# One Perceiver layer: cross-attention with seven key units ahead of the transposes, self-attention weighing four tiles at once

## What was changed

In `attend`, the scores of batch b+1 are made at the end of batch b, ahead of the rows product; seven key units stand before the transposes and one between transposes and scores. The factors are turned into spare columns of the score banks. Key 257 is widened by VectorE to 32 columns a head group and transposed once; its parts take 128 partitions. ScalarE's second output copy moves to the next batch. In `self_attend` the loop is written out, `weigh` runs once for four tiles, each in a column quarter of its own, and two of the four placing copies go from VectorE to GpSimd. The core of the diff:

```diff
 # attend, TensorE
 def one(i, k):
-    pe.wait_ge(q_lo, 2 * i + k + 1)
-    for g in range(HG):                          # scores of this batch
-        ...
-        done.then_inc(scores_ready, 1)
-    if within(i, k - 1):
-        pe.wait_ge(out_copied, CC * (2 * i + k))
-    turn_factors(2 * i + k + 1, [k_rstd[:, t, :] for t in range(ST)])
+    turn_factors(i, k)
     if within(i, k + 1):
         keys(i, k + 1, range(0, 1))
+    if within(i, k - 1):
+        pe.wait_ge(out_copied, CC * b)
     ...                                          # spread matmuls
-        keys(i, k + 1, range(1, 5))
+        keys(i, k + 1, range(1, FIRST))          # FIRST = 7
     ...                                          # transposes of the probabilities
-    for g in range(HG):
-        done = pe.transpose(ps_scores[0][0:LAST, g * P:(g + 1) * P],
-                            probs[:, g, L:S].to_broadcast([P, LAST]), ident[:, :])
-    done.then_inc(probs_turned, 1)
+    pe.wait_ge(last_widened, b + 1)
     if within(i, k + 1):
-        keys(i, k + 1, range(5, UNITS))
-    pe.wait_ge(probs_lo, 3 * (2 * i + k) + 3)
+        pe.wait_ge(keys_squared, unit(i, k + 1, (FIRST - 1) // 2 * 2 + 1))
+    pe.transpose(ps_keys[0][:, 0:P], last_wide[:, :],
+                 ident[:, :]).then_inc(last_prob_turned, 1)
+    if within(i, k + 1):
+        keys(i, k + 1, range(FIRST, UNITS))
+        scores(i, k + 1)
+    pe.wait_ge(probs_lo, ST * b + ST)
+    pe.wait_ge(parts_made, HG * b + HG)
 # attend, ScalarE
 def one(i, k):
+    if within(i, k - 1):
+        out_copy(i, k - 1, 1)
     ...
-    squares(i, k + 1, range(1, 2))
+    squares(i, k + 1, range(1, 3))
     for g in range(HG):
         ...                                      # exponentials
-        if g == 1:
-            squares(i, k + 1, range(2, 3))
-    squares(i, k + 1, range(3, 5))
+        if g >= 1:
+            squares(i, k + 1, range(2 + g, 3 + g))
+    squares(i, k + 1, range(6, FIRST))
     ...
 # attend, VectorE
 def one(i, k):
-    rows_high(i, k)
     ...                                          # turned_parts, low half
+    rows_high(i, k)
     ...
-    sums(i, k + 1, range(1, 2))
+    sums(i, k + 1, range(1, 3))
     ...                                          # shares, probabilities
-    sums(i, k + 1, range(2, 5))
+    dve.tensor_copy(last_wide[:, :].rearrange("p (g q) -> p g q", g=HG),
+                    probs[:, :, L:S].to_broadcast([P, HG, Q])).then_inc(last_widened, 1)
+    sums(i, k + 1, range(3, FIRST))
     ...                                          # probs_hl, low half
-    dve.tensor_tensor(prob_parts[2 * Q:LAST, :], ps_scores[0][2 * Q:LAST, :],
-                      prob_parts[2 * Q:LAST, :].bitcast(F32), ALU.subtract).then_inc(probs_lo, 1)
-    sums(i, k + 1, range(5, UNITS))
+    last_parts(i, k)                             # four of 32 partitions x 128
+    sums(i, k + 1, range(FIRST, UNITS))
 # self_attend, TensorE
-def weigh(i, k, t, half):
-    ...
-    for h in range(half * H // 2, (half + 1) * H // 2):
-        done = pe.matmul(ps_o[quadrant((T * k + t) % 4), h // 4 % 2, h % 4 * P:(h % 4 + 1) * P],
-                         v_sb[k % 2][:, t, h * D:(h + 1) * D], own[t][:, h, :],
-                         start=True, stop=True)
+def weigh(group, quarter):
+    ...
+    for h in range(4):
+        head = 4 * quarter + h
+        for i in range(TOGETHER):                # TOGETHER = 4
+            v = v_sb[(T * group + i // T) % 4]
+            done = pe.matmul(ps_o[quarter % 2][quadrant(i), h * P:(h + 1) * P],
+                             v[:, i % T, head * D:(head + 1) * D], own[i][:, head, :],
+                             start=True, stop=True)
```

More of the change, by code:

```diff
@@ L517, in attend @@
     UNITS = ST * KN
-    LAST = 2 * Q + 1
+    SPARE = SP2
+    ROLES = 3
+    FIRST = 7
     wk_rows, wv_rows = [w.rearrange("(c p) (j n) -> j p c n", p=P, n=BANK) for w in (wk, wv)]
@@ L535, in attend @@
         rows_in = [mem.sbuf(f"rows_in{i}", [P, ST, C]) for i in range(2)]
-        row_in = [mem.sbuf(f"row_in{i}", [LAST, C]) for i in range(2)]
+        row_in = [mem.sbuf(f"row_in{i}", [P, C]) for i in range(2)]
         rows_hl = mem.pair("rows", [P, ST, C])
-        row_parts = mem.sbuf("row_parts", [LAST, C], F32R)
+        row_parts = mem.sbuf("row_parts", [P, C], F32R)
         q_in = [mem.sbuf(f"q_in{i}", [P, CC, H * Q]) for i in range(2)]
@@ L556, in attend @@
         probs_hl = mem.pair("probs", [P, ST, H * Q])
-        prob_parts = mem.sbuf("prob_parts", [LAST, H * Q], F32R)
+        prob_parts = mem.sbuf("prob_parts", [P, H * Q], F32R)
+        last_wide = mem.sbuf("last_wide", [P, HG * Q])
+        last_signed = mem.sbuf("last_signed", [P, P], F32R)
+        roles = mem.sbuf("roles", [P, ROLES])
+        row_sign = mem.sbuf("row_sign", [P, 2])
+        prob_sign = mem.sbuf("prob_sign", [P, 2])
+        spread_f32 = mem.sbuf("spread_f32", [P, HG, P])
+        spread = mem.sbuf("spread", [P, HG, P], F32R)
+        turned_parts = mem.sbuf("turned_parts", [P, L], F32R)
         places = places_in(room)
@@ L591, in attend @@
         keys_root = mem.sem("keys_root")
+        roles_drawn = mem.sem("roles_drawn")
+        roles_half = mem.sem("roles_half")
+        roles_made = mem.sem("roles_made")
+        parts_cleared = mem.sem("parts_cleared")
+        turned = mem.sem("turned")
         spread_filled = mem.sem("spread_filled")
         spread_made = mem.sem("spread_made")
-        turned = mem.sem("turned")
         turned_hi = mem.sem("turned_hi")
@@ L600, in attend @@
         factor_out = mem.sem("factor_out")
+        last_widened = mem.sem("last_widened")
+        last_prob_turned = mem.sem("last_prob_turned")
+        last_prob_signed = mem.sem("last_prob_signed")
+        parts_made = mem.sem("parts_made")
         factor_last = mem.sem("factor_last")
@@ L715, in last_keys, with turn_factors @@
                     done.then_inc(keys_ready, 1)
[L717 to L720, removed]
+                def turn_factors(i, k):
+                    b = 2 * i + k
+                    pe.wait_ge(keys_root, ST * b + ST + 1)
+                    for t in range(ST):
+                        done = pe.transpose(ps_scores[0:H, t, SPARE:SPARE + P], k_rstd[:, t, :], ident[:, :])
                     done.then_inc(turned, 1)
@@ L733, in keys, with scores @@
                         done.then_inc(keys_ready, 1)
-                def one(i, k):
+                def scores(i, k):
                     pe.wait_ge(q_lo, 2 * i + k + 1)
@@ L739, in one @@
                             done = three_products(
-                                pe, ps_scores[g][:, 0:SP2], [w[:, c, g * P:(g + 1) * P] for w in q_hl],
+                                pe, ps_scores[:, g, 0:SP2], [w[:, c, g * P:(g + 1) * P] for w in q_hl],
                                 [w[:, c, :] for w in ctx_t_hl[k % 2]], c == 0, c == CC - 1)
                         done.then_inc(scores_ready, 1)
-                    if within(i, k - 1):
-                        pe.wait_ge(out_copied, CC * (2 * i + k))
-                    turn_factors(2 * i + k + 1, [k_rstd[:, t, :] for t in range(ST)])
+                def one(i, k):
+                    b = 2 * i + k
+                    turn_factors(i, k)
                     if within(i, k + 1):
                         keys(i, k + 1, range(0, 1))
-                    pe.wait_ge(turned_lo, 2 * i + k + 2)
+                    if within(i, k - 1):
+                        pe.wait_ge(out_copied, CC * b)
+                    pe.wait_ge(turned_lo, b + 2)
                     for g in range(HG):
@@ L784, in _ @@
                 keys(0, 0, range(UNITS))
-                turn_factors(0, [last_rstd[:, :]])
+                pe.wait_ge(keys_root, 1)
+                pe.transpose(ps_scores[0:H, HG - 1, SPARE:SPARE + P], last_rstd[:, :],
+                             ident[:, :]).then_inc(turned, 1)
                 pe.wait_ge(spread_made, 1)
@@ L792, in _ @@
                 pe.wait_ge(last_kept, 1)
+                scores(0, 0)
                 by_pairs(pe, one, 1)
@@ L807, in squares, with out_copy @@
                             square(unit(i, k, u), u % 2, False)
[L809 to L812, removed]
-                def one(i, k):
-                    turned_high(2 * i + k + 1, L)
+                def out_copy(i, k, c):
+                    if c == 0 and within(i, k - 2):
+                        act.wait_ge(stored[k % 2], 16 * (i + k // 2))
+                    act.wait_ge(out_ready, CC * (2 * i + k) + c + 1)
+                    act.activation(out_sb[k % 2][:, c, :], ps_turn[c][:, :], ACT.Copy).then_inc(out_copied, 1)
+                def one(i, k):
+                    b = 2 * i + k
+                    if within(i, k - 1):
+                        out_copy(i, k - 1, 1)
+                    act.wait_ge(turned, b + 2)
+                    act.activation(turned_parts[0:H, :].rearrange("h (t p) -> h t p", t=ST),
```

(225 more changed lines are left out.)

241 lines of the change are left out of this document (102 added, 139 removed).

## The computation

```python
x = x + xattn(layernorm(x), ctx)     # 64 batches, 32 queries, 257 keys, 16 heads of 128
x = x + attn(layernorm(x))           # 64 batches, 32 tokens, 16 heads of 32
x = x + ffn(layernorm(x))            # 8 experts, the best 2 of each token

# xattn: q = rmsnorm(x @ Wq), k = rmsnorm(ctx @ Wk), v = ctx @ Wv
scores = einsum('bhqd,bkhd->bhqk', q, k) / sqrt(128)
out = einsum('bhqk,bkhd->bqhd', softmax(scores), v) @ Wo
# attn: q, k, v = x @ Wqkv.T
out = softmax(q @ k.T / sqrt(32)) @ v      # then the projection
```

## The kernel as it stood

| | |
|---|---|
| median of 3 runs | 2589.96 us (2589.66 to 2590.01) |
| the profiled execution: its time | 2588.24 us |
| its span | 2586.5 us |
| TensorE busy | 2435.8 us (94%) |
| VectorE busy | 1599.5 us (62%) |
| ScalarE busy | 1203.0 us (47%) |
| GpSimd busy | 1077.3 us (42%) |
| mean granted TensorE clock | 0.969 |

### One profiled run, no edit

One profiled execution on the slowest core, in us unless ns is written; L12 is line 12 of the kernel. 1 busy time (PEld: TensorE's weight loads), 2 busy tenths in 40 slices (PEclk: granted clock), 3 DMA queues, 4 the chain that ended last, 5 costly groups with the idle time before them and its releaser, 6 DMA issues. The chain is left out here.

```text
span 2586.5 us, 43851 instructions
## 1 busy us (share of the span) xinstructions
PE 2435.8 (94%) x14003; PEld 2060.7 (80%) x14003; DVE 1599.5 (62%) x3764; ACT 1203.0 (47%) x2314; POOL 1077.3 (42%) x926
## 2 busy tenths in 40 slices
PE   7999969999999999999999999799998999768997
PEld 5888858888888888888888888688887888557896
DVE  6555546666666666666666666654445565575774
ACT  4333325555555555555555555543332444314664
POOL 3444435555555555555555555300000000023775
PEclk9999989999999999999999999899998999877998
DMA  4343342222222222222222222475541000453665
GB/s 154 115 122 117 110 148 70 77 73 73 84 86 73 73 73 92 79 73 73 82 89 73 73 73 91 124 200 146 137 107 49 1 1 1 159 187 66 114 115 82
DMA packets 211267, 241.74 MB, mean 93 GB/s; under 512 B 10560, under 2 KB 161280, under 8 KB 209920
## 3 DMA queue, kind: packets, MB, share of 16 engines
q1 hardware_dynamic: 200896, 216.73, 26.7%
q0 software_dynamic: 10304, 24.12, 5.4%
HBM read 152.74 MB, written 88.08 MB: 93 GB/s over the span
## 5 line engine op out<-in xcount | busy, mean ns | idle before, releaser
L801 ACT ACTIVATE a_k_sq<-a_ps_keys 128x512 f32<-128x512 f32 x516 | 306.2, 593 | 326.9 <-PE a_ps_keys L23 221.2
L21 PE MATMUL a_ps_keys<-a_wk_hi,a_ctx_t_hi 128*128 128x512 f32 x1024 | 422.6, 413 | 3.8 <-ACT a_k_sq L801 3.8
L23 PE MATMUL a_ps_keys<-a_wk_hi,a_ctx_t_lo 128*128 128x512 f32 x1024 | 405.0, 395 | 0.0
L22 PE MATMUL a_ps_keys<-a_wk_lo,a_ctx_t_hi 128*128 128x512 f32 x1024 | 404.2, 395 | 0.0
L868 DVE TENSOR_REDUCE a_k_ms<-a_k_sq 128x4 f32<-128x512 f32 x512 | 344.1, 682 | 80.2 <-ACT a_k_sq L801 61.0
L1002 POOL TENSOR_TENSOR a_k_rstd<-a_k_var,all_minus_half 128x16 f32<-128x16 f32 x128 | 372.7, 2912 | 14.5 <-PE a_ps_turn L720 4.1
L21 PEld LDWEIGHTS a_ps_keys<-a_wk_hi,a_ctx_t_hi 128*128 128x128 f32 x1024 | 192.9, 188 | 51.0 <-issue 4.1
L23 PEld LDWEIGHTS a_ps_keys<-a_wk_hi,a_ctx_t_lo 128*128 128x128 f32 x1024 | 192.9, 188 | 46.2
L22 PEld LDWEIGHTS a_ps_keys<-a_wk_lo,a_ctx_t_hi 128*128 128x128 f32 x1024 | 193.9, 189 | 37.0
L982 POOL TENSOR_TENSOR a_q_lo<-a_q_in,a_q_hi 128x1024 fp32r<-128x1024 f32 x64 | 160.7, 2511 | 117.5 <-DVE a_q_hi L906 117.5
L998 POOL TENSOR_TENSOR a_k_var<-a_k_ms,all_eps 128x16 f32<-128x16 f32 x128 | 27.5, 215 | 415.0 <-DVE a_k_ms L868 415.0
(11 more groups left out here) (301 smaller groups left out, 6838.4 us busy)
## 6 DMA issues: line engine op xcount, KB each, us to landing
scores_scratch<-q_staged SPq DMA_DIRECT2D x64, 512.0 KB, 4.1
a_q_in<-scores_scratch SPq DMA_DIRECT2D x64, 512.0 KB, 4.1
values_scratch<-kept_x_res SPq DMA_DIRECT2D x64, 512.0 KB, 2.9
ahead_u_in<-values_scratch SPq DMA_DIRECT2D x64, 512.0 KB, 5.2
a_ctx_t_in<-in_ctx_t SPq DMA_DIRECT2D x64, 258.0 KB, 4.2
a_rows_in<-in_ctx_rows SPq DMA_DIRECT2D x64, 256.0 KB
all_raw<-in_experts SPq DMA_DIRECT2D x8, 1473.5 KB, 7.0
q_x_in<-in_x SPq DMA_DIRECT2D x8, 512.0 KB, 5.6
```

What stands on the lines that cost most here:

```text
L21: pe.matmul(out, left_hi, right_hi, start=first, stop=False)
L22: pe.matmul(out, left_hi, right_lo, start=False, stop=False)
L23: return pe.matmul(out, left_lo, right_hi, start=False, stop=last)
L801: act.activation(k_sq[place][:, :], ps_keys[place][:, :], ACT.Square, scale=float(P) ** -0.5).then_inc(keys_squared, 1)
```

## Forecast, written ahead of the run

The prediction took TensorE to bound the cross-attention loop and keep nearly busy in self-attention: 2590 us before, plus 90 us of waits, minus 36 us in self-attention, gives 2644 us, range 2585 to 2690 us.

## Timing with the edit

Change in run time: +4.4%.

| | before | after |
|---|---|---|
| median | 2589.99 us (2589.66 to 2593.65, 4 runs) | 2702.69 us (2701.29 to 2707.68, 4 runs) |
| the profiled execution: its time | 2588.24 us | 2701.29 us |
| its span | 2586.5 us | 2699.3 us |
| one cross-attention batch, mean of 63 | 20.08 us | 22.52 us |
| first self-attention scores to last weighing matmul | 229.1 us | 184.1 us |

The ratio is 1.0435, with a 95% interval of 1.0417 to 1.0453: slower by 113 us. A batch is the time between two turnings of the factors: the first of them stands at 388.6 us in both traces, that of the last batch at 1653.9 us before and at 1807.6 us after. By the starts of the first self-attention scores, 1985.4 us before and 2143.6 us after, the cross-attention and what hangs on it lost 158 us; from there to the last weighing matmul 45 us came back. 158 - 45 = 113.

The account below looks back on a forecast made before the run.

Parts of the forecast that it names:

- The direction and the mechanism: Cross-attention: slower, chance 0.77, because TensorE's gapless matmul chain must newly wait for key unit 6 squared, late by VectorE's order.
- the saving of three transposes: Cross-attention, TensorE: four transposes of the last key become one, taking off 0.3 to 0.5 us a batch.
- The size of the wait: Cross-attention, TensorE: a wait of about 1.7 us, net 1.4 us over 63 batches, or +90 us.
- the price of the row operations: Cross-attention, VectorE: the row casts take 1.1 us and can begin only once the rows matmuls end.
- the square that it read as waiting 1.59 us already before: Cross-attention: square 6, said to have waited 1.59 us for VectorE already in the kernel before.
- The place of the wait: Cross-attention, TensorE: at the one transpose of the last key, wanted at 12.1 us, with square 6 ending at 13.7 us.
- The saving in self-attention: Self-attention weighing matmuls, four side by side: 36 us counted of 47 us, from 65.7 us against 18.9 us for scores.
- the last block: Self-attention: the part where TensorE is not busy nearly throughout, so 36 us of the 47 us were counted.
- The strongest way to the other side: Cross-attention: VectorE's sums in time, no wait; 0.3 us a batch and 36 us come off, 2535 us; faster given 0.2.

## Review

### Why the prediction was wrong

**The main cause.** The change is slower by 113 us because VectorE's work of a cross-attention batch comes 2.3 us later: the three row operations now stand behind the turning of the factors, ahead of the scaling and the sums, and one of them ran beside a GpSimd operation and took 1.62 us. The keys of a batch come in eight units, 0 to 7, and each is squared by ScalarE and summed by VectorE. The sums hold the squares, the squares hold the two key banks, and TensorE, which had no gap before, stops in every batch. With GpSimd's operation moved away the kernel took 2625.1 us; with the three VectorE operations moved behind the first sums too, 2566.7 us; the change took 2702.7 us. These two moves give back 136 of the 159 us that the cross-attention lost.

**The direction and the mechanism** were right: TensorE bounds the cross-attention, the saving of three transposes is small, and the squares, late by VectorE's order, put waits into a chain that had none.

**The size of the wait was wrong**: 1.7 us a batch less 0.3 us saved, 90 us in all, against 2.44 us a batch and 159 us measured (the changed kernel less the kernel with the new self-attention alone). The step that failed is the price of the row operations, 1.1 us, read from their old place; at the new one they fill 2.3 us. The third of them took 1.62 us, and 0.485 us once GpSimd's low half of the rows was moved: 1.14 us, where the move gave back 1.21 us a batch. I had not asked what would run on GpSimd at the new place. It was in the kernel: that operation is released by VectorE's second row operation, so it starts with the third. Before, GpSimd came to it only after a root, and in all 64 batches VectorE's third row operation (1009.38 to 1009.79 us in the batch below) had ended by then:

```profile
1007.15 2.91 POOL L1002 TENSOR_TENSOR a_k_rstd<-a_k_var,all_minus_half 128x16 f32<-128x16 f32 x1
...
1010.30 1.29 POOL L992 TENSOR_TENSOR a_rows_lo<-a_rows_in,a_rows_hi 128x512 fp32r<-128x512 f32 x1
```

So GpSimd was not still at the old place either. Beside the root, of 16 columns, the third row operation, then of one partition, took 0.41 us; it is the larger operation that held it up.

With this one term right the size comes out: without the collision a batch took 21.31 us, 1.23 more than before, where the prediction had 1.4. That it fits so well is in part luck. Those 1.23 us are a wait of 0.63 us at unit 5, which the prediction did not have, and one of 1.06 us at the transpose, less what was saved. And the prediction's own terms, added up, make a wait of about 1.5 us, not 1.7, and 75 us, not 90; the square that it read as waiting 1.59 us already before was that of key unit 4, not of unit 6.

The Trainium skill, in "SBUF — State Buffer", section "Who interferes with whom", says that a VectorE instruction with two SBUF inputs contends with a GpSimd instruction that reads SBUF, because the port pair that they share is an exclusive lock. The trace after agrees: 0.485 us alone, 1.62 us beside a GpSimd operation of 1.30 us, and VectorE ended 0.27 us behind it. The root of before shows no such hold-up: 2.91 us of GpSimd, and 0.41 us of a VectorE operation with two SBUF inputs inside them.

**The place of the wait was only half right.** The prediction put all of it at the transpose of the last key, which waits for square 6. The larger wait is earlier: key unit 5 waits for square 3, which stands behind two exponentials and needs sum 1, 114 us in sum against 49 us at the transpose. The granted clock, which the prediction did not speak of, fell behind that gap in 17 of the 63 batches, which took 22.73 us against 22.45 us for the others: about 5 us in all. With the wait at the transpose taken away and all else left, the kernel gained only 17 us, because unit 7 and the last scores then waited in its place. With the row operations moved, it was the one large wait left, 65.6 us, and taking it away gave about as much: the kernel went from 2566.7 to 2548.1 us.

**The saving in self-attention** was forecast at 36 us; the new self-attention with the old cross-attention took 2543.9 us against 2588.6, 45 us less. I had taken off 11 us for the last block, and the runs show 3. The mechanism, four column quarters side by side, showed as 65.7 us of TensorE falling to 18.0; no run separates its share of the 45 us from that of the written-out loop and of the two placing copies on GpSimd. The Trainium skill, in "TensorE: Matmul & The Clock Gate", section "Part 3: Packing small matmuls — row/col tiling", has 2.38 times for three column tiles. The trace shows 3.6 times for four.

**The strongest way to the other side**, that VectorE gets through in time, was real but not what this kernel did: with the row operations out of the way and the transpose in another bank it took 2548 us, against 2535 us as forecast. A batch of 20.06 us is then no shorter than the 20.08 us before: what the single transpose saves is taken back by a wait of 0.34 us at unit 7 and 0.25 us at the last scores.

What no run settles: why the clock fell in those 17 batches and not in the 46 with the same gap, and whether an order of the new cross-attention without these last waits would be faster than the old one.

### What to carry to other kernels

When an operation moves to another place in its engine's queue, price it by what the other engines do at the new place, not by the row at the old one; above all ask which operation its own result releases. In a chain with two buffers, work moved ahead of what releases them cost the consumer most of its length here: 1.21 us a batch for an operation 1.14 us longer, 0.92 us for three operations of 1.2 us. A change that joins two edits is two changes: here one was worth 45 us and the other cost 159.

### What the runs showed of the hardware

- One VectorE instruction of 128 partitions by 256 columns with two SBUF inputs took 485 ns with GpSimd still and 1620 ns with a GpSimd operation of 1300 ns beside it, though VectorE's record began 0.05 us before GpSimd's. Before, one of 1 partition by 256 columns took 0.41 us inside a GpSimd operation of 128 by 16 elements and 2.91 us.
- After about 1.76 us without a matmul the granted clock fell in 17 of 63 batches (0.62 over the next 4.5 us in one) and stayed at 1.00 in 46; with a wait of 0.63 us there it stayed at 1.00 in all 63.
- Weighing matmuls with 32 output partitions, four in turn on four column quarters of one bank, took 18.0 us for 512, against 65.7 us when successive ones went to the same quarter.
